# Windowed attention on one core: other steps for the side work, query rows copied by one engine, relative positions in 32 by 32 blocks

## The edit

Three things change. The zeros around the relative-position weights go: the tile keeps one 32 by 32 block for each head on the partitions of that head, and each matmul becomes four, of 32 rows and 32 columns of weights, one for each head, with the same queries. The query copies of all four heads are made by ScalarE, where VectorE made two of them; the semaphore between them goes with its waits. Most side tasks stand in other steps.

```diff
-place("aggregate", 1, 0, [5])
-place("transpose", 1, 0, [8, 10, 14, 15, 15, 17, 19, 21, 22, 23])
-place("project", 0, 1, [0, 0, 1, 2, 3, 3, 4, 5, 6, 6, 7, 8, 9])
-place("project", 0, 2, [9, 9, 10, 11, 12, 12, 13, 14, 16, 17, 20, 21, 22])
-place("project", 1, 0, [23, 25, 25, 26, 27, 28, 29, 30, 30, 30, 30, 32, 32])
-place("out", -1, 0, [5, 18, 18, 19, 24, 26, 27, 31])
-place("spread", 1, 0, [1, 1, 2, 2, 2, 2, 3, 4, 4, 4])
-place("normalise", 1, 0, [7, 8, 10, 10, 10, 11, 11, 11, 11, 11])
-INVERSE_AT = 6
-RESIDUAL = {23: (0, 0), 24: (0, 1), 25: (0, 2), 26: (0, 3), 2: (-1, 4), 3: (-1, 5), 4: (-1, 6), 5: (-1, 7)}
+place("aggregate", 1, 0, [6])
+place("transpose", 1, 0, [9, 9, 11, 11, 14, 16, 18, 19, 22, 23])
+place("project", 0, 1, [0, 0, 1, 2, 3, 3, 4, 5, 5, 6, 6, 7, 7])
+place("project", 0, 2, [7, 8, 10, 12, 13, 13, 14, 15, 15, 16, 17, 20, 22])
+place("project", 1, 0, [24, 25, 26, 26, 26, 27, 28, 28, 29, 29, 31, 32, 32])
+place("out", -1, 0, [10, 18, 19, 21, 23, 25, 27, 30])
+place("spread", 1, 0, [1, 1, 2, 2, 2, 2, 2, 2, 4, 5])
+place("normalise", 1, 0, [8, 8, 8, 9, 9, 9, 11, 11, 11, 13])
+INVERSE_AT = 7
+RESIDUAL = {25: (0, 0), 26: (0, 1), 27: (0, 2), 28: (0, 3), 1: (-1, 4), 2: (-1, 5), 3: (-1, 6), 4: (-1, 7)}
...
-        relw = sb("relw", [P, 2, WS, GH, HD])
+        relw = sb("relw", [P, 2, WS, HD])
...
-                for head in range(GH // 2):
+                for head in range(GH):
                     rows = slice(head * HD, (head + 1) * HD)
                     at = 64 * (head % 2)
                     last = nc.scalar.activation(qaug[at:at + HD, g, head // 2, first:first + size], src[rows, :],
...
-                if kind == "k" and h == 0:
-                    return
-                if kind == "q":
-                    dve.wait_ge(q_plain, (i * NG + g) * 3 + h + 1)
-                    first, size = PIECES[h]
-                    for head in range(GH // 2, GH):
-                        rows = slice(head * HD, (head + 1) * HD)
-                        at = 64 * (head % 2)
-                        last = nc.vector.tensor_scalar(qaug[at:at + HD, g, head // 2, first:first + size],
-                                                       ps[rows, bank, 0:size], qkb[rows, g:g + 1], None, ALU.add)
-                    last.then_inc(q_heads, 1)
+                if kind == "q" or (kind == "k" and h == 0):
                     return
...
-                        last = nc.tensor.matmul(dst[:, m:m + (nr - 1) * places + 1:places, :],
-                                                relw[:, 0 if kind == "h" else 1, at + m, :, :].rearrange("p j c -> p (j c)"),
-                                                src, start=(kind == "h"), stop=True, skip_group_check=True)
+                        for head in range(GH):
+                            own = slice(head * HD, (head + 1) * HD)
+                            last = nc.tensor.matmul(dst[own, m:m + (nr - 1) * places + 1:places, :],
+                                                    relw[own, 0 if kind == "h" else 1, at + m, :], src[own],
+                                                    start=(kind == "h"), stop=True, skip_group_check=True)
...
                 elif TASKS[k][0] == "q":
                     pe.wait_ge(q_ready, (i * NG + g) * 3 + int(TASKS[k][1]) + 1)
-                    pe.wait_ge(q_heads, (i * NG + g) * 3 + int(TASKS[k][1]) + 1)
```

More of the change, by code:

```diff
@@ L244, in attention_block @@
         xhT_done, xnT_ready = sem("lnT"), sem("xnt")
-        proj_done, q_plain, q_ready, q_heads, v_ready, kb_ready = sem("proj"), sem("qstd"), sem("qev"), sem("qevd"), sem("vev"), sem("kb")
+        proj_done, q_plain, q_ready, v_ready, kb_ready = sem("proj"), sem("qstd"), sem("qev"), sem("vev"), sem("kb")
         k0_ready, k1_ready = sem("kev0"), sem("kev1")
@@ L304, in _ @@
             for j in range(GH):
-                sp.dma_start(relw[j * HD:(j + 1) * HD, 0, :, j, 0:WS], w["rel_h"]).then_inc(tables_loaded, 16)
-                sp.dma_start(relw[j * HD:(j + 1) * HD, 1, :, j, WS:2 * WS], w["rel_w"]).then_inc(tables_loaded, 16)
+                sp.dma_start(relw[j * HD:(j + 1) * HD, 0, :, 0:WS], w["rel_h"]).then_inc(tables_loaded, 16)
+                sp.dma_start(relw[j * HD:(j + 1) * HD, 1, :, WS:2 * WS], w["rel_w"]).then_inc(tables_loaded, 16)
             for b in range(NG):
@@ L358, in _ @@
         def _(pool):
-            nc.gpsimd.memset(relw[:, :, :, :, :], 0.0).then_inc(zeroed, 1)
+            nc.gpsimd.memset(relw[:, :, :, :], 0.0).then_inc(zeroed, 1)
             nc.gpsimd.memset(prob[:, :, :, :], 0.0).then_inc(zeroed, 1)
@@ L763, in scores @@
                     pe.wait_ge(q_ready, (group + 1) * 3)
-                    pe.wait_ge(q_heads, (group + 1) * 3)
                     pe.wait_ge(k0_ready, group + 1)
@@ L846, in _ @@
                     pe.wait_ge(q_ready, n - 7)
-                    pe.wait_ge(q_heads, n - 7)
                 if n == 11:
```

## What the kernel has to compute

```python
# x (8, 32, 32, 384); 12 heads of HD = 32; windows of WS = 14 by 14 (padded to 42 by 42: 9 windows an image)
qkv = win.reshape(Bn, N, D) @ qkv_w + qkv_b
q, k, v = ...                                   # (Bn * HEADS, N, HD)
attn = einsum('bqc,bkc->bqk', q * HD ** -0.5, k)
Rh, Rw = rel_pos_h[coords], rel_pos_w[coords]   # (WS, WS, HD)
rel_h = einsum('bhwc,hkc->bhwk', r_q, Rh)
rel_w = einsum('bhwc,wkc->bhwk', r_q, Rw)
attn = softmax(attn + rel_h[..., None] + rel_w[..., None, :])
out = einsum('bqk,bkc->bqc', attn, v)
x = shortcut + out @ proj_w + proj_b
x = x + gelu(layer_norm(x) @ fc1_w + fc1_b) @ fc2_w + fc2_b
# then the second block: transform, two small layers of 8 blocks, threshold, transform back
```

## The kernel as it stood

| | before |
|---|---|
| median of 3 runs | 2984.2 us (2982.47 to 2997.97) |
| the profiled execution's own time | 3002.94 us |
| its span | 3000.8 us |
| TensorE matmul busy | 2771.1 us (92%) |
| TensorE weight load busy | 2142.4 us (71%) |
| VectorE busy | 1525.1 us (51%) |
| ScalarE busy | 1376.6 us (46%) |
| GpSimd busy | 693.2 us (23%) |

### One profiled run, no edit

How to read it: one execution, slowest core, us unless ns; L and a number is a source line. 1 busy time by engine, 2 the same in 40 slices (tenths; PEclk the granted TensorE clock), 3 DMA queues, 4 the chain that set the end, 5 groups by cost and what they waited for, 6 DMA issues and landing times. The chain is left out here.

```text
span 3000.8 us, 54415 instructions
## 1 busy us (share of the span) xinstructions
PE 2771.1 (92%) x20252; PEld 2142.4 (71%) x20252; DVE 1525.1 (51%) x3375; ACT 1376.6 (46%) x4123; POOL 693.2 (23%) x668
## 2 busy tenths in 40 slices
PE   4989999999999999999978999999999987999996
PEld 3666666666666666667647888898888975766773
DVE  4667667667675776756644333333333323333335
ACT  3555555555555555555525443433434423444440
POOL 1223233233333333333232111121111110111110
PEclk9889999899998999989988999999999998999998
DMA  4000010100101001000022111011111115663337
GB/s 137 1 16 8 1 44 22 35 31 2 43 22 41 25 1 44 22 22 22 6 97 67 49 37 57 32 42 52 34 45 47 40 47 145 154 156 92 92 89 275
DMA packets 100411, 164.71 MB, mean 55 GB/s; under 512 B 16085, under 2 KB 93781, under 8 KB 98885
## 3 DMA queue, kind: packets, MB, share of 16 engines
q1 hardware_dynamic: 78760, 132.62, 15.2%
q10 hardware_dynamic: 21472, 29.67, 2.8%
HBM read 98.55 MB, written 63.70 MB: 54 GB/s over the span
## 5 line engine op out<-in xcount | busy, mean ns | idle before, releaser
L413 ACT ACTIVATE prob<-ps,nmax 98x196 f32<-98x196 f32 (+2 forms) x1056 | 433.4, 423 | 573.9 <-DVE nmax L503 573.4
L384 POOL TENSOR_TENSOR prob<-prob,rinv 98x784 f32<-98x784 f32 (+2 forms) x264 | 394.3, 1494 | 1036.1 <-DVE rinv L509 1035.9
L712 PE MATMUL ps<-xT,wqkv 128*128 128x392 f32 (+2 forms) x720 | 292.0, 550 | 27.7 <-ACT xT L424 24.9
L781 PE MATMUL ps<-kaug,qaug 64*98 64x196 f32 (+2 forms) x2496 | 242.8, 347 | 54.8 <-DVE attnT L540 38.8
L1076 ACT ACTIVATE p_hid<-psp,p_fc1b 128x512 f32<-128x512 f32 x192 | 132.5, 690 | 338.1 <-PE psp L1171 218.9
L1169 PE MATMUL psp<-p_w_hi,p_hid_hi 128*128 128x384 f32 x768 | 266.5, 347 | 0.0
L503 DVE TENSOR_REDUCE nmax<-ps 98x4 f32<-98x784 f32 (+2 forms) x264 | 255.1, 967 | 20.1 <-PE ps L781 9.0
L781 PEld LDWEIGHTS ps<-kaug,qaug 64*98 64x98 f32 (+2 forms) x2496 | 148.7, 148 | 159.7 <-issue 141.0
L1170 PE MATMUL psp<-p_w_lo,p_hid_hi 128*128 128x384 f32 x768 | 259.0, 337 | 0.0
L1171 PE MATMUL psp<-p_w_hi,p_hid_lo 128*128 128x384 f32 x768 | 258.8, 337 | 0.0
L1144 DVE TENSOR_TENSOR p_hid_lo<-p_hid,p_hid_hi 128x512 fp32r<-128x512 f32 x192 | 132.9, 692 | 238.8 <-ACT p_hid_hi L1080 238.8
(11 more groups left out here) (151 smaller groups left out, 4873.8 us busy)
## 6 DMA issues: line engine op xcount, KB each, us to landing
ztm<-z SPq DMA_DIRECT2D x68, 192.0 KB, 3.6
y<-yo ACTq DMA_DIRECT2D x17, 768.0 KB, 3.4
xr<-in_x SPq DMA_DIRECT2D x16, 768.0 KB, 4.6
x<-xr SPq DMA_DIRECT2D x16, 768.0 KB, 3.8
p_xt<-x SPq DMA_DIRECT2D x64, 192.0 KB, 3.0
x<-p_xt SPq DMA_DIRECT2D x64, 192.0 KB, 2.3
z<-p_zt SPq DMA_DIRECT2D x64, 192.0 KB, 1.9
xres<-x SPq DMA_DIRECT2D x8, 1536.0 KB, 13.1
```

The costliest lines, as they stand in the source:

```text
L384: nc.gpsimd.tensor_tensor(pr, pr, rinv[0:nq, q % 3, :].unsqueeze(2).to_broadcast([nq, GH, KEYS]), ALU.mult).then_inc(prob_ready, 1)
L413: last = nc.scalar.activation(prob[0:nq, q % 3, head, :], ps[0:nq, 2 * (q % 2) + head % 2, (head // 2) * KEYS:(head // 2 + 1) * KEYS], ACT ...
L712: last = nc.tensor.matmul(ps[:, bank, 0:size], wqkv[:, c, base:base + P], xT[:, parity, c, first:first + size], start=(c == 0), stop=(c == ...
L781: last = nc.tensor.matmul(ps[SECOND * s:SECOND * s + tokens(n), 2 * (q % 2) + head % 2, (head // 2) * KEYS:(head // 2 + 1) * KEYS], qaug[h ...
```

## Timing with the edit

Run time went down by 2.3%.

| | before | after |
|---|---|---|
| median | 2983.3 us of 4 runs (2980.8 to 2998.0) | 2923.2 us of 4 runs (2915.9 to 2924.1) |
| the profiled execution's own time | 3002.9 us | 2924.1 us |
| TensorE matmul busy | 2771.1 us (92%) | 2713.8 us (93%) |
| VectorE busy | 1525.1 us | 1441.3 us |
| ScalarE busy | 1376.6 us | 1452.5 us |

The ratio is 0.977, with a 95% interval of 0.975 to 0.980: 60 us. The profiled execution of before is some 20 us longer than its median, so about that much of any difference between the two traces belongs to that execution and not to the change.

A forecast was written before the change was run, and what follows sets the result against it. TensorE was taken to set the pace in the attention, busy 190.3 of 200 us. From 2984.2 us, 30 for cheaper matmuls and 12 for shorter waits with the moved tasks gave 2942 us, 8 times in 10 between 2900 and 2984.

The forecast's parts named there:

- the 30 us that it expected of the cheaper matmuls: Attention, relative-position matmuls: 30 us taken off, chosen between 52 us less and next to nothing.
- their share of 12 us: Attention, TensorE's waits on VectorE: with the moved side tasks, about 12 us may go.
- leaves a little more either way: Attention: the granted clock of 0.95 could shift the time a little; no term in the sum.
- one wait, on VectorE's output copies: Attention: TensorE waited 37.4 us on these copies; with the moved tasks, about 12 us may go.
- What shortens TensorE's own work counts nearly in full: Attention: TensorE sets the pace, busy 190.3 of 200 us, so its savings shorten the kernel almost fully.
- The price of the blocks: Relative-position matmuls: 36 ns for 96 queries, 24 ns for 64, 139 us in all where they were 190.5.
- the strongest rival: Small blocks on different rows do not overlap: about 60 ns each, 303 us, ending near 3085 us; slower overall 0.10.
- the two more ScalarE copies: Query tasks: 570 ns each for the longer form, some 80 us over 72 tasks; ScalarE has room.
- VectorE's relief: Query copies: VectorE loses as much work as ScalarE gains, some 80 us, and a 135.7 us wait on ScalarE.

## Review

### Why the prediction held in time and failed in its main term

The forecast was 2942 us, within 2900 to 2984. The time was 2923.2, inside, with the direction right and the gain half as large again as forecast. The sum behind it was wrong in what it gave to each part: the 30 us that it expected of the cheaper matmuls did not come, and the moved side tasks brought far more than their share of 12 us. That the two misses partly made up for each other is luck.

**The main cause is the moved side tasks.** With them alone the kernel took 2935.8 us, 48 to 54 us less than before; with only them taken back out of the changed kernel it took 2958.6 us, 35 us more than with them. They ended two waits of TensorE: 18.0 us for ScalarE's copies of the normalised input and 13.4 us for VectorE's key copies. In that trace TensorE's idle time in the attention is 65.4 us where it was 92.9, and its busy time is 38.5 us shorter with the very same matmuls, mostly as the granted clock went from 0.96 to 0.98. The clock is the smaller part of the gain, though, as the traced execution of before had a low one: another, whose clock over the whole program was 0.971 where the kernel with the moved tasks has 0.972 to 0.973, still took 43 us more than that kernel. The forecast saw the clock and said that it "leaves a little more either way". It put the moved tasks and the shorter gaps together at 12 us, and the moved tasks alone brought 48 to 54. That is the term that was mis-sized most. It looked at one wait, on VectorE's output copies, and at none of the others. Which of the moved tasks ended which wait was not tried one by one.

**The step that failed: "What shortens TensorE's own work counts nearly in full".** The forecast gave 30 us to the 32 by 32 blocks. Alone, in the old steps, they brought 28 us (2966.3 against 2994.5; 17 against the 2983.3 of the first comparison), so there the step held roughly. In the change they bring nothing: with the 128 by 128 weights put back in the changed kernel it took 2918.8 us, against 2923.2 and 2924.4 with the blocks. TensorE was busy 17.7 us less in the attention for them and idle 23.5 us more. In the new steps the tasks for the row positions, the only ones that the blocks shorten, are followed by a copy on ScalarE and by one on VectorE behind it, and TensorE's next tasks wait for their banks. In the group that was looked at, ScalarE first has four key copies to make, and the stretch from their start to the key projection took 9.93 us without the blocks and 9.84 us with them, although the tasks for the rows were 1.37 us shorter. So TensorE, busy 95% of a stretch (190.3 of 200 us before the change), still works at the pace of others in the steps where a bank comes free late. The Trainium skill warns of the same in "TensorEngine Tiling (Array Packing)", Performance Considerations: tiling makes TensorE quicker and not the copies out of PSUM, which can then become the limit. The trace agrees, with 20.6 us of waits on that VectorE copy (12.0, 4.9 and 3.7) in the changed kernel.

**The price of the blocks held as a total, by luck.** Forecast 139 us in the stretch from 100 to 1700 us, measured 145.1, from 190.5. The forecast gave all small matmuls of one length one price, 36 ns for 96 queries and 24 ns for 64. At the full clock the tasks for the row positions took 1.08 us for 48 matmuls of 96 queries and 1.10 us for 64 of 64 queries, about 23 and 17 ns each. Those for the column positions took 1.94 and 1.96 us, about 40 and 31 ns each, where the 128 by 128 weights took 1.99 and 1.98 us: there the blocks save next to nothing. Nor is all of the fall from 190.5 theirs: in the new steps, from 70 us on, this work was busy 176.9 us with the 128 by 128 weights and 147.5 us with the blocks. That the rows cost so little rests on the overlap of heads: with the same matmuls ordered head by head, and at the same full clock, those two tasks took 3.14 and 3.18 us, about 65 and 50 ns a matmul, and the kernel, whose clock fell as well, 3367.0 us. That order is what the strongest rival, no overlap at about 60 ns each, would have looked like. The Trainium skill, "TensorE: Matmul & The Clock Gate", section on packing small matmuls, says that a weight load overlaps with matmuls in flight only where the row group differs. The two orders agree with it, 1.08 us against 3.14. No run tells whether the loads or the matmuls themselves are what no longer overlaps.

**The copies.** The forecast took the two more ScalarE copies for affordable, and they were: ScalarE went from 110.6 to 131.9 us of a stretch of 200. VectorE's relief did what was said of it: TensorE's wait on VectorE's output copies fell from 39.0 to 12.7 us when the copies moved in the new steps, and the kernel from 2935.8 to 2918.8 us. In the old steps, with the blocks, the copies were worth 7.7 us only, and there TensorE waited 16.5 us for a bank that ScalarE had not emptied. What they are worth depends on the steps, as with the blocks.

### What to carry to other kernels

Where several engines share banks, sum TensorE's waits by cause before giving a cheaper matmul its full price: in this kernel the order of the side tasks was worth 54 us by itself, and the cheaper matmuls 28 us or nothing, by that order alone. Gains of parts do not add; a part should be measured alone and also taken out of the whole, as the second shows what it is still worth. Blocks of different heads belong next to each other in the program, since the same matmuls in another order took nearly three times as long at the same clock (3.14 us against 1.08), and more when the clock fell.

### What the hardware showed that was not expected

The lower clock level came without an idle gap. In the kernel that runs all small matmuls of one head before those of the next, TensorE was busy in every microsecond of this stretch (windows as above: length, busy times, granted clock), while the 112 small matmuls ran from 1034.29 on:

```profile
1034.00:1036.00 2.00, 2.00 (x44) 1.85 (x37) 1.71 (x3) 1.95 (x6) 2.00 (x2) 1.00 0.03 8
1036.00:1038.00 2.00, 2.00 (x32) 2.00 (x29) 0.00 (x0) 1.39 (x7) 0.27 (x1) 0.73 0.00 0
1038.00:1040.00 2.00, 2.00 (x28) 2.00 (x28) 1.13 (x2) 0.84 (x2) 0.00 (x0) 0.50 0.00 0
```

The granted clock goes from 1.00 to 0.50, the lower of its two levels (1.2 of 2.4 GHz), with matmuls running one block at a time; over that kernel's attention it is 0.82, where the changed kernel with the same matmuls interleaved has 0.98. In the kernel before it fell after an idle gap instead: TensorE waited 2.30 us up to 900.07, and its windows then show this:

```profile
898.00:902.00 4.00, 1.93 (x16) 1.57 (x16) 4.00 (x10) 3.04 (x11) 1.46 (x1) 0.90 0.00 0
902.00:906.00 4.00, 4.00 (x33) 3.60 (x31) 1.92 (x3) 3.20 (x11) 1.50 (x1) 0.50 0.00 0
```

The clock then stayed at 0.50 up to 914. Twelve us at half the clock give up about 6 us, so this gap went with a loss of more than its own length.

The blocks are also not equally quick. At the full clock the tasks for the rows (h0 and h1) take 1.08 and 1.10 us for 48 and 64 matmuls, and those for the columns, of the same sizes, take longer:

```profile
939.53 1.94 PE L689 MATMUL ps<-qstd,relw 32*32 32x96 f32 x48
...
942.07 1.96 PE L689 MATMUL ps<-qstd,relw 32*32 32x64 f32 x64
```

Their counterparts with the 128 by 128 weights, in the same steps and also at a clock of 1.00:

```profile
937.76 1.99 PE L687 MATMUL ps<-qstd,relw 128*128 128x96 f32 x12
...
940.06 1.98 PE L687 MATMUL ps<-qstd,relw 128*128 128x64 f32 x16
```

So the blocks shorten the rows tasks (1.55 and 2.00 us with the 128 by 128 weights) and leave the column tasks as they were. The column tasks read queries that lie 32 elements apart, where the rows tasks read 32 in a row, and they add to what the bank already holds. That either is why was not tried.
